# The gradient loop of a tower's test-time-training layer: turning tokens earlier, slopes moved, gradient products of 64 columns

### Which function is being tuned?

```python
def _lmm(Ws, bs, x):
    for i in range(L):                      # L = 2
        x = x + silu(x @ Ws[i] + bs[i])
    return x
...
    keys = x @ Wk
    queries = x @ Wq
    values = x @ Wv
    alr = (sigmoid(x @ Wlr + blr) * MAX_ALR).reshape(-1)
    def loss_fn(params):
        preds = _lmm(Ws_, bs_, keys).reshape(-1, D)
        per_tok = mean((preds - tgt) ** 2, axis=-1)
        return sum(per_tok * alr)
    gWs, gbs = grad(loss_fn)((Ws, bs))
    def adamw_step(p, g):
        return p * (1.0 - LR * WD) - LR * g / (sqrt(g * g) + EPS)
    nWs, nbs = adamw_step(Ws, gWs), adamw_step(bs, gbs)
    retrieved = _lmm(nWs, nbs, queries)
```

### What was edited?

- TensorE turns the tokens (`to_rows(x, ...)`) right after the first pair of wide products, and layer 2's gradient only after the second pair; layer 1's gradient is turned after the third pair. Silu's rows are turned ahead of the gradient products, not behind them.
- Gradient products have 64 columns. Layer 2's take tokens and silu as before; layer 1's take the tokens alone, even tiles into one half of the partitions and odd tiles into the other, which `wk_twice` adds up after the loop. A group of 512 columns has 48 products of 64 columns where it had 32 of 128.
- VectorE does the slope of layer 1 for the next group at the end of a group, behind the sum of gradients, and computes the error ahead of the weighting of layer 1's gradient rows. ScalarE copies the tokens' rows ahead of layer 2's silu.
- Three small weight blocks are split in the loop (groups 1 to 3), the other eight after it.

```diff
@@ TensorE: once, ahead of the loop
-            mm(P[0:D, 6, 0:D], con[0:D, C_LESS0:C_LESS0 + D], fraw[0:D, F_KV:F_KV + D],
-               start=True, stop=True).then_inc(S["less0_ps"], 1)
+            for r in halves:
+                last = mm(P[r, 6, 0:D], con[0:D, C_LESS0:C_LESS0 + D], fraw[0:D, F_KV:F_KV + D], start=True, stop=True)
+            last.then_inc(S["less0_ps"], 1)
@@ TensorE: gradient(g)
-                pe.wait_ge(S["dz_saved"], 2 * g + 2)
-                pe.wait_ge(S["xs_saved"], 2 * g + 2)
-                n = 2 * GROUP_W[g] // CHUNK
-                for t in range(n):
-                    for c in halves:
-                        for k, r in enumerate(halves):
-                            last = mm(P[c, B_DZ + 1 - k, GRAD_AT:GRAD_AT + 2 * D], xs_rows[g % 2][r, t, c],
-                                      dz_rows[r, t, :], start=t == 0, stop=t == n - 1)
+                n = 2 * GROUP_W[g] // CHUNK
+                xs = xs_rows[g % 2]
+                def add(t, out, rows, cols, layer, first, last):
+                    for k, r in enumerate(halves):
+                        ins = mm(P[out, B_DZ + 1 - k, GRAD_AT + cols.start:GRAD_AT + cols.stop], xs[r, t, rows],
+                                 dz_rows[r, t, layer], start=first, stop=last)
+                    return ins
+                low, high = halves
+                pe.wait_ge(S["xs_saved"], 2 * g + 2)
+                pe.wait_ge(S["dz_saved"], 2 * g + 2)
+                for t in range(n):
+                    add(t, low, low, high, high, t == 0, t + 1 == n)
+                    add(t, high, high, high, high, t == 0, t + 1 == n)
+                for t in range(0, n, 2):
+                    add(t, low, low, low, low, t == 0, t + 2 == n)
+                    last = add(t + 1, high, low, low, low, t == 0, t + 2 == n)
                 last.then_inc(S["grad_ps"], 1)
@@ TensorE: the loop, behind z2's early part and da; the order of the new text, waits as shown
+                if g < GROUPS:
+                    if g >= 1:
+                        pe.wait_ge(S["xs_saved"], 2 * g)
+                    else:
+                        pe.wait_ge(S["x1f_ready"], GROUPS)
+                    to_rows(x, g, (B_XS, B_XS + 1), 0, lambda r: w_turn[r, :], "xs_turned")
+                if g < GROUPS:
+                    if g >= 1:
+                        pe.wait_ge(S["kmv_used"], g)
+                    pe.wait_ge(S["curve1"], 3 * g + 1)
+                    other_half(B_KMV, w_kmv, x, g, True, False).then_inc(S["early_ps"], 1)
+                    pe.wait_ge(S["early_ps"], 2 * g + 1)
+                    same_half(B_Z2, lambda r: w_w1[r, :], s1, g, False, True).then_inc(S["z2_ps"], 1)
+                if g >= 1:
                     if g >= 2:
                         pe.wait_ge(S["grad_added"], g - 1)
                     to_rows(dz2f, g - 1, (B_DZ + 1, B_DZ), 0, own_half, "dz_turned")
...
+                if g + 1 < GROUPS:
+                    pe.wait_ge(S["curve1"], 3 * g + 2)
+                    other_half(B_Z1, w_z1, x1f[:, cols_of(g + 1)], g + 1, True, True).then_inc(S["z1_ps"], 1)
                 if g < GROUPS:
+                    pe.wait_ge(S["early_ps"], 2 * g + 2)
+                    same_half(B_KMV, own_half, s1, g, False, True).then_inc(S["kmv_ps"], 1)
                 if g >= 1:
                     pe.wait_ge(S["dz1_ready"], g)
                     pe.wait_ge(S["dz_saved"], 2 * g - 1)
                     to_rows(dz1f, g - 1, (B_DZ + 1, B_DZ), 0, own_half, "dz_turned")
                 if g < GROUPS:
+                    pe.wait_ge(S["xs_saved"], 2 * g + 1)
+                    to_rows(si1[g % 2], g, (B_XS + 1, B_XS), GRAD_AT, own_half, "xs_turned")
                 if g >= 1:
                     gradient(g - 1)
-                if g < GROUPS:
-                    pe.wait_ge(S["xs_saved"], 2 * g + 1)
-                    to_rows(si1[g % 2], g, (B_XS + 1, B_XS), GRAD_AT, own_half, "xs_turned")
@@ TensorE: behind the loop
-            mm(P[:, B_DA, 0:D], wk_less0[0:D, :], gsum[0:D, 0:D], start=True, stop=True)
+            mm(P[:, B_DA, 0:D], wk_twice[:], gsum[:, 0:D], start=True, stop=True)
...
@@ ScalarE: the loop (the rates and the tokens' rows now ahead of layer 2's silu, tanh and silu less 1)
-                if 1 <= g <= len(SPLIT):
-                    high_part(g - 1)
...
                 rows_saved(xs_rows[k], D, GRAD_AT, w, 2 * g + 2)
+                if 1 <= g <= SPLIT_EARLY:                       # SPLIT_EARLY = 3
+                    high_part(g - 1)
+            for n in range(SPLIT_EARLY, len(SPLIT)):
+                high_part(n)
@@ VectorE: the loop
+            slope1(0)
             for g in range(GROUPS):
                 if g >= 1:
                     before_first(g - 1)
                     weighted_rows(g - 1, D, 2 * g - 1)
-                    slope1(g)
-                    weighted_rows(g - 1, 0, 2 * g)
-                else:
-                    slope1(g)
...
                 V.tensor_tensor(error[:, 0:w], P[:, B_KMV, 0:w], si2[:, 0:w], ALU.add).then_inc(S["kmv_used"], 1)
+                if g >= 1:
+                    weighted_rows(g - 1, 0, 2 * g)
...
                 if g >= 1:
                     add_gradient(g - 1)
+                if g + 1 < GROUPS:
+                    slope1(g + 1)
...
-                if 1 <= g <= len(SPLIT):
+                if 1 <= g <= SPLIT_EARLY:
                     low_part(g - 1)
@@ VectorE: behind the loop
             dve.wait_ge(S["grad_ps"], GROUPS)
+            low_part(SPLIT_EARLY)
             add_gradient(GROUPS - 1)
             dve.wait_ge(S["grad_added"], GROUPS)
             V.tensor_tensor(gsum[:], gparts[:, 0, :], gparts[:, 1, :], ALU.add).then_inc(S["gsum_ready"], 1)
+            low_part(SPLIT_EARLY + 1)
+            low_part(SPLIT_EARLY + 2)
             dve.wait_ge(S["gfold_ps"], 1)
...
+            low_part(SPLIT_EARLY + 3)                           # behind w1_pair
+            low_part(SPLIT_EARLY + 4)
...
+                for n in range(SPLIT_EARLY + 5, len(SPLIT)):    # in recall, between the layers
+                    low_part(n)
```

More of the change, by code:

```diff
@@ L206, in vit_block @@
         gparts = sb("gparts", [128, 2, 2 * D])
-        wk_less0 = sb("wk_less0", [128, 2 * D])
+        wk_less0, wk_twice = [sb(n, [128, 2 * D]) for n in ("wk_less0", "wk_twice")]
         own = sb("own", [128, OWN * TOK])
@@ L519, in vit_block @@
             SPLIT.append((mraw[:, part], wmh[:, part], wml[:, part], 1))
+        SPLIT_EARLY = 3
         FIRST_LOADS = ((fraw[:], A["fw"]), (con[:, 0:C_FIRST], A["con"][:, 0:C_FIRST]), (ws[:], A["ws"]))
@@ L807, in _ @@
                               True).then_inc(S["da_ps"], 1)
-                    if g >= 2:
-                        pe.wait_ge(S["grad_added"], g - 1)
-                    to_rows(dz2f, g - 1, (B_DZ + 1, B_DZ), 0, own_half, "dz_turned")
                 if g < GROUPS:
-                    if g == 0:
+                    if g >= 1:
+                        pe.wait_ge(S["xs_saved"], 2 * g)
+                    else:
                         pe.wait_ge(S["x1f_ready"], GROUPS)
-                    else:
+                    to_rows(x, g, (B_XS, B_XS + 1), 0, lambda r: w_turn[r, :], "xs_turned")
+                if g < GROUPS:
+                    if g >= 1:
                         pe.wait_ge(S["kmv_used"], g)
@@ L824, in _ @@
                     same_half(B_Z2, lambda r: w_w1[r, :], s1, g, False, True).then_inc(S["z2_ps"], 1)
-                    if g >= 1:
-                        pe.wait_ge(S["xs_saved"], 2 * g)
-                    to_rows(x, g, (B_XS, B_XS + 1), 0, lambda r: w_turn[r, :], "xs_turned")
                 if g >= 1:
-                    pe.wait_ge(S["dz1_ready"], g)
-                    pe.wait_ge(S["dz_saved"], 2 * g - 1)
-                    to_rows(dz1f, g - 1, (B_DZ + 1, B_DZ), 0, own_half, "dz_turned")
+                    if g >= 2:
+                        pe.wait_ge(S["grad_added"], g - 1)
+                    to_rows(dz2f, g - 1, (B_DZ + 1, B_DZ), 0, own_half, "dz_turned")
                 if g == 0:
@@ L847, in _ @@
                 if g >= 1:
-                    gradient(g - 1)
+                    pe.wait_ge(S["dz1_ready"], g)
+                    pe.wait_ge(S["dz_saved"], 2 * g - 1)
+                    to_rows(dz1f, g - 1, (B_DZ + 1, B_DZ), 0, own_half, "dz_turned")
                 if g < GROUPS:
@@ L852, in _ @@
                     to_rows(si1[g % 2], g, (B_XS + 1, B_XS), GRAD_AT, own_half, "xs_turned")
+                if g >= 1:
+                    gradient(g - 1)
             pe.wait_ge(S["gsum_ready"], 1)
-            mm(P[:, B_DA, 0:D], wk_less0[0:D, :], gsum[0:D, 0:D], start=True, stop=True)
+            pe.wait_ge(S["later_loaded"], 16 * len(LATER_LOADS))
+            mm(P[:, B_DA, 0:D], wk_twice[:], gsum[:, 0:D], start=True, stop=True)
             mm(P[:, B_DA + 1, 0:D], wk_less0[:], gsum[:, D:2 * D], start=True, stop=True)
[L858 to L861, removed]
```

(14 more changed lines are left out.)

### What does the profiler show before the change?

How to read it: one execution, slowest core, us unless ns; L and a number is a source line. 1 busy time by engine, 2 the same in 40 slices (tenths; PEclk the granted TensorE clock), 3 DMA queues, 4 the chain that set the end, 5 groups by cost and what they waited for, 6 DMA issues and landing times.

```text
span 352.9 us, 8807 instructions; the slowest of 8 cores (349.7 to 352.9 us)
## 1 busy us (share of the span) xinstructions
PE 300.7 (85%) x3736; PEld 190.5 (54%) x3736; DVE 222.1 (63%) x470; ACT 184.4 (52%) x354; POOL 44.0 (12%) x67
## 2 busy tenths in 40 slices
PE   2999679999999976836699789979887998999996
PEld 2364246766666665415584456645445464665563
DVE  2246757878888884476979636762554867654452
ACT  1599858766777560132390234457666464444441
POOL 8001100000000000002500001120430221111211
PEclk9999989999999997585879757998989998999999
DMA  6997000000000000000000000000000000000000
GB/s 152 315 246 157 3 3 4 4 4 4 4 6 5 5 2 4 0 0 0 1 2 0 0 0 2 0 2 0 4 1 0 2 0 0 2 21 3 2 13 10
DMA packets 4454, 8.64 MB, mean 24 GB/s; under 512 B 2528, under 2 KB 3232, under 8 KB 4288
## 3 DMA queue, kind: packets, MB, share of 16 engines
q1 hardware_dynamic: 4416, 8.09, 9.3%
HBM read 7.68 MB, written 0.40 MB: 23 GB/s over the span
## 4 chain that ended last, share of the span: by engine, by line
PE 63%; DVE 21%; ACT 7%; issue 4%; DMA 2%; POOL 1%; SPq 0%; DVEq 0%; ACTq 0%
PE P L1102 10%; PE P L775 7%; PE P L753 5%; DVE mx L1685 5%; PE P L762 5%; PE P L709 4%; PE P L1004 4%; PE P L1127 4%; PE P L1124 3%; PE P L961 3%; PE P L1017 3%; PE P L747 3%; DVE dz_rows L1525 3%; DVE dsum L1488 2%; DMA x1f<-in_patches 2%
## 5 line engine op out<-in xcount | busy, mean ns | idle before, releaser
L1393 ACT ACTIVATE su<-P 128x448 f32<-128x448 f32 (+3 forms) x48 | 23.8, 498 | 37.0 <-PE P L1102 34.7
L1685 DVE TENSOR_REDUCE mx<-P 112x1 f32<-112x336 f32 (+5 forms) x80 | 34.0, 478 | 12.8 <-PE P L964 9.4
L1102 PE MATMUL P<-xm,wmh 128*128 128x448 f32 (+3 forms) x96 | 36.0, 377 | 3.6 <-ACT su L1393 1.7
L1340 ACT ACTIVATE pt<-P 112x672 f32<-112x672 f32 (+3 forms) x44 | 26.2, 643 | 23.0 <-PE P L1004 22.8
L1797 DVE TENSOR_TENSOR hh<-su,P 128x448 f32<-128x448 f32 (+3 forms) x48 | 26.3, 560 | 11.5 <-ACT su L1393 9.9
L1102 PE MATMUL P<-xm,wml 128*128 128x448 f32 (+3 forms) x96 | 33.0, 346 | 0.0
L961 PE MATMUL P<-kx,qx 128*112 128x336 f32 (+4 forms) x80 | 29.4, 416 | 2.0 <-DVE mx L1685 1.6
L1180 ACT ACTIVATE si<-P,fraw 128x512 f32<-128x512 f32 (+1 forms) x26 | 17.4, 670 | 22.1 <-PE P L747 22.1
L775 PEld LDWEIGHTS P<-dz_rows,xs_rows 64*64 64x64 f32 x784 | 22.4, 138 | 10.4 <-DVE dz_rows L1525 10.4
L1102 PEld LDWEIGHTS P<-xm,wmh 128*128 128x128 f32 (+1 forms) x96 | 17.9, 187 | 16.3 <-issue 9.8
L775 PE MATMUL P<-dz_rows,xs_rows 64*64 64x128 f32 x784 | 25.7, 282 | 1.0 <-DVE dz_rows L1525 1.0
(11 more groups left out here) (237 smaller groups left out, 661.6 us busy)
## 6 DMA issues: line engine op xcount, KB each, us to landing
x1f<-in_patches SPq DMA_DIRECT2D x2, 768.0 KB, 11.5
mraw<-in_w SPq DMA_DIRECT2D x2, 724.0 KB, 17.6
x1f<-in_patches SPq DMA_DIRECT2D x1, 832.0 KB, 13.6
con<-in_con SPq DMA_DIRECT2D x1, 823.0 KB, 15.6
rope<-in_rope SPq DMA_DIRECT2D x1, 588.0 KB, 16.5
x1f<-in_patches SPq DMA_DIRECT2D x1, 512.0 KB, 7.9
own<-in_own SPq DMA_DIRECT2D x1, 392.0 KB, 9.8
w<-in_w SPq DMA_DIRECT2D x1, 384.0 KB, 18.8
```

Source lines behind the costliest of these rows:

```text
L1102: last = mm(P[0:m, b + n % 2, 0:width(c)], w[:, o:o + m], xm[j][:, tok_cols(c)], start=(w is wmh), stop=(w is wml))
L1340: nc.scalar.activation(pt[0:TP, kb % 2, 2 * hp:2 * hp + 2, q0:q1], P[0:TP, b:b + 2, unread:unread + q1 - q0], ACT.Exp, scale=float(HD) ** ...
L1393: nc.scalar.activation(su[0:r, n % 2, 0:w], P[0:r, 2 + n % 2, 0:w], ACT.Silu).then_inc(S["silu_done"], 1)
L1685: V.reduce_max(part, flat[0:TP, o:o + k1 - k0], axis=AX.X).then_inc(S["smax_read"], 1)
```

### What were the times without the change?

| quantity | before |
|---|---|
| median of 3 runs | 355.79 us (353.63 to 356.45) |
| profiled execution: its time, span of the slowest core | 354.72 us, 352.9 us |
| TensorE, VectorE, ScalarE busy, share of the span | 85%, 63%, 52% |
| from 59 to 131 us: TensorE, VectorE, ScalarE busy | 65.82, 60.37, 51.07 of 72.00 us |
| one 512-column slope, error or gradient on VectorE | 0.68 to 0.69 us |
| one sum of gradients in SBUF on VectorE | 0.415 us |
| splitting one expert block: VectorE, ScalarE | 0.59, 0.61 us |
| one matmul of a gradient product (128 columns), of a turn (64 columns) | 272, 219 ns from start to end |

### What did the forecast say?

VectorE's round was to bound the loop at 6.91 us a group: 3.0 us gained over 11 groups, about 0.6 at the end, against up to 0.3 at the start and a 0.59 split; about -2.9, so 352.8 us (349.0 to 356.5).

### Did it help?

The kernel now needs 2.0% more time.

The changed kernel took 363.7 us (median of 5, lowest 359.97) against 355.79 us: ratio 1.0205, 95% interval 1.015 to 1.026. It is slower, by about 7 us. Two of the five executions (375.11 and 376.63 us) had the cores of one die at a lower clock; the ratio leaves them out, and the other three took 359.97 to 363.7 us. The profiled execution took 363.7 us, with a span of 361.0 us on the core shown (352.9 us before).

What follows compares the result with a forecast made beforehand.

Steps and rivals of the forecast that it cites:

- 96 gradient matmuls at 13.6 ns each: In each group's gradient burst on TensorE: 96 instructions of 64 columns take about 1.5 us, 0.47 us less than before.
- the period, forecast 0.27 us shorter: In the loop, repeating every 7.18 us: 6.91 us a group, 0.27 us gained in 11 groups, 3.0 us.
- VectorE's round: In the loop, from dsum through error and gradient rows to hand-over: bounds each group at 6.91 us with less TensorE work.
- The forecast loss of up to 0.3 us at the start of the loop: At the start: no gain, and perhaps 0.3 us lost by the copy ahead of silu.
- the copy that was to cost it: The copy ahead of silu, which may lose 0.3 us at the start.
- The warning: In the loop: TensorE at half clock for two groups' worth, about 5 us each, near 362 us; slower by over 1% 0.14.

### Why was the prediction wrong?

**Main cause.** The prediction was 352.8 us; the kernel took 363.7 us against 355.79 us (ratio 1.0205). With gradient products of 64 columns TensorE gets to the end of a block of its instruction stream before the next block can be used. In the changed kernel it stops for 0.5 to 1.8 us (median 1.2) inside the gradient products of 6 or 7 of the 12 groups of 512 columns, and 2 or 3 times more in the turns (the short matmuls of `to_rows`), always at places that are multiples of 256 instructions apart, whatever instruction stands there; it goes on about 1.4 us after a transfer of 16 KB of instructions has landed. The time from one group to the next (the period) rose from 7.18 us to 7.87 to 8.13. With the old products put back in the new order the stops were gone but for one on one core, the period was 6.99 to 7.04 us and the kernel took 353.85 us, ratio 0.9965 to the kernel before; with the new products alone in the old order it took 360.87 us, ratio 1.014.

The Trainium skill, page "Runtime: NRT & Kernel Launch", section "Instruction fetch mechanics", says that an engine's instructions come in 16 KiB blocks of 256, fetched while the current block runs, and that the cost of crossing a block's end is "mostly hidden". The trace agrees on the size (packets of 16,384 bytes, edges 256 records apart); it was hidden in the kernel before (median 2.66 us between landing and use), and was not in the changed one (1.40 us, with stops of over 1 us).

**The step that failed: 96 gradient matmuls at 13.6 ns each, 1.5 us in all and 0.47 us less than before.** The prediction took the rate from a burst of 32 turns and carried it to the burst of 96 matmuls of the new products; that the instructions themselves might come too late was put at nothing. As work of TensorE the 1.5 us is nearly right: where they were not interrupted, bursts of 96 took 1.53 to 1.63 us in the changed kernel with 32 one-column products put ahead of everything, which shift the rest of the stream by 128 instructions. In the changed kernel the bursts shown took 2.85 to 2.96 us, stop included (95.67 to 98.63 in one group), where the old ones took 1.98 us. In the new order the turns of layer 1's gradient, the turns of silu and the products follow with nothing wide between them, 320 loads and matmuls, more than a block. In place of 0.47 us less, the burst took 0.9 to 1.0 us more, and the period, forecast 0.27 us shorter, grew by 0.7 to 0.9 us.

**VectorE's round, forecast to bound the loop at 6.91 us a group: its length came out, that it is the bound is not shown.** Groups without a harmful stop had periods of 6.76 and 6.84 us with the stream shifted by 128 instructions, and of 6.93 to 7.09 us in a kernel with three more one-column products a group, whose 512 instructions keep the block edges in place. So some 0.1 to 0.4 us a group was there to be gained, and was buried by stops of 0.5 to 1.8 us. But the chain of waits in those groups goes through TensorE's wide products, turns and burst and a single VectorE step of 0.70 us: TensorE's own order closes at least as late as VectorE's round.

**The new order: smaller in the whole kernel than in a period.** With the old products in the new order the period fell by 0.14 to 0.19 us, and the interval of the ratio, 0.9925 to 1.0006, still touches no change. The forecast loss of up to 0.3 us at the start of the loop was mis-sized, and for another reason than the copy that was to cost it: the first period grew from 7.60 us to as much as 9.23, on a core whose granted clock was 0.50 (1.2 GHz) from 50 to 56 us, behind 4 us in which TensorE was busy for 1.58; on the core where it was 1.00 (2.4 GHz), behind 2.35 busy of those 4 us, the period was 7.43 us. The slowest core of that run is the one with 9.23.

**The warning named the right side and, for the loop, the wrong cause.** A halved clock during the pauses ahead of the products, for two groups' worth of the loop, was to give 362 us. From 59 to 131 us the granted clock was 1.00 throughout, as before. The lower level did show in the first groups: from 50 to 56 us the granted clock was 0.50 to 0.77 on the eight cores of the changed kernel (0.72 to 1.00 before), behind 4 us in which TensorE was busy for 0.64 to 2.33 (2.02 to 3.33 before). What that cost in the changed kernel was not separated from the stops. That the number nearly fits is luck.

**How far the cause is shown.** Eight cores stop at the same instruction numbers; 128 instructions put ahead left the numbers and so moved the stops through the program; and with 512 instructions a group, 37 products more ahead of the loop changed its period from 7.32 to 7.51 up to 7.49 to 8.32 us. The mere count of instructions in a burst is not the cause: 16 one-column products added to the old ones made the burst as long in instructions, and gave one stop a core; that burst lasts 2.4 us, so its edges are reached later, which is argued from the times and was not varied alone. That kernel still took 362.78 us, by the added work. Two things stay open. A block's transfer began 1.0 to 2.6 us behind the edge before in the changed kernel and -0.1 to 1.5 us in the kernel before, so that a part of the lateness is a late start and not only faster use; what sets the start was not tried. Nor was it tried why one late block is often followed by more.

### What carries over to other kernels?

Count instructions beside columns: work cut into more and shorter matmuls saves streaming time, and asks for more of the instruction stream in less time. When a burst shows a gap put down to nothing ("issue") that moves by a constant number of instructions in each round, compare its place with the blocks of the instruction queue before looking for a semaphore. As the runs here suggest, a loop near that limit is tuned by its densest stretch of some 256 instructions and by where the edges fall, not by its mean.

### What was not expected of the hardware?

- TensorE went on into a new block of 256 instructions no sooner than 1.18 us, and where it stood waiting mostly about 1.4 us, after the block's transfer had landed; the transfer itself took 0.9 to 1.5 us.
- Instructions that compute nothing of use can move a loop's period by 0.9 us (7.43 against 8.32 us on the slowest cores), by shifting the rest of the stream.
- Unbroken, a burst of 96 loads and matmuls of 64 columns took 1.53 to 1.63 us; less some 0.2 us for the last one, that is 14 to 15 ns each, near the 13.6 ns of a burst of 32.
